# A DMA-fed prediction kernel: weights packed beside the samples, three slots, a loop on TensorE, squared factors made per group, a new order at the end

## The chip, the cores and the metric

The kernel runs on one core of a Trainium2 chip. The metric is the device time in microseconds (us) of one execution; lower is better. A core has TensorE (PE in the profile, with its weight loads as PEld), VectorE (DVE), ScalarE (ACT), GpSimd (POOL) and SyncE (SP, which here only issues DMAs), and 16 DMA engines that bring data from HBM.

## The reference

512 samples `x` with 12,500 features each go through a factorization machine and a small network on the same 16 embeddings:

```python
x_reg = input_data @ W_lin.T + b_lin                  # 512 x 1
emb = input_data @ factors                            # 512 x 16
sum_squared = jnp.square(emb.sum(axis=1))
squared_sum = (jnp.square(input_data) @ jnp.square(factors)).sum(axis=1)
h = jax.nn.relu(emb @ W1.T + b1)                      # 128 wide
h = jax.nn.relu(h @ W2.T + b2)                        # 64 wide
dnn_out = h @ W3.T + b3
x = x_reg + 0.5 * (sum_squared - squared_sum)[:, None] + dnn_out
x = 0.5 + jax.nn.sigmoid(x) * 5.0
```

All values are 32-bit floats. `x` has 25.6 MB, `factors` and `W_lin` together 0.85 MB; everything else is small.

## The kernel before, in words

The host transposes `x`, so that features lie on the partitions: 98 chunks of 128 features (the last has 84), each 128 x 512. Eight chunks form a group of 2 MB; ten groups go through the four slots of `x`. SP issues each group's DMA once the group four before it has been used (`groups_used`, line 156). The remaining chunks come in seven transfers of 4, 4, 2, 2, 2, 2 and 1 chunks into a buffer of their own, `xt`, with no wait, and the 84-row chunk `xs` comes at the start, behind the weights.

All weights (`w`, 17 columns for each chunk: 16 factors and the linear weight) come in one DMA at the start. From them VectorE makes -0.5 times the squared factors (`fsq`, line 216) and sums them over the 16 embeddings (`g`, line 219), one column for each chunk.

For each group TensorE multiplies 17 weight columns with `x` into `emb` (line 288) while ACT and DVE each square one half of the group (lines 184 and 213); then it multiplies the one column `g` with the squares into `sqs` (line 291). A chunk's result goes to one of four groups of 32 PSUM partitions (`QUAD`), in turn, so that four matmuls run side by side. Each 32-bit matmul appears twice in the profile.

The order of the end is written out by hand. The squares of the last three transfers of the tail go directly into `fin`, the sum that ends in the sigmoid, by `row_product`: four products of 128 columns each, one for each quarter of the samples (8 matmul records). `fin` also takes the biases, `sqs`, the linear part and half the squared sum of embeddings. When `emb` is complete, ACT copies it in four quarters (line 194); TensorE makes the 128-wide layer (line 342), DVE and ACT apply relu to two quarters each, TensorE makes the 64-wide layer (line 347) and the last products, ACT the sigmoid (line 208), DVE the scaling (line 247), and SP stores the result (line 163). The whole program is unrolled: TensorE has 526 matmul and 526 weight load records.

Of the kernel before, what the change touches and what calls it, by code (L numbers as in the profile page):

```python
# [14 lines left out]
E = 16  # L28
H1, H2 = 128, 64
QUAD = 32  # L30
TILES = P // QUAD
HALF = B // 2
BLOCK = B // TILES
# [4 lines left out]
SHORT = CHUNKS - 1  # L38
GROUP = 2 * TILES
RING = 4  # L40
SLOTS = 2
GROUPS = 10
HEAD = GROUPS * GROUP
TAIL = (4, 4, 2, 2, 2, 2, 1)
DIRECT = len(TAIL) - 3
TAIL_CHUNKS = sum(TAIL)
assert HEAD + TAIL_CHUNKS == SHORT
# [5 lines left out]
C_B1 = C_W3 + 2  # L53
C_B2 = C_B1 + 1
C_BIAS = C_B2 + 1
C_LIN = C_BIAS + 1
# [4 lines left out]


def build(nc, weights, x_groups, x_tail, x_short, params, out):
    with ExitStack() as ctx:
# [9 lines left out]
        x = sb("x", [P, RING, GROUP * B])  # L74
        sq = sb("sq", [P, SLOTS, GROUP * B])
        xt = sb("xt", [P, TAIL_CHUNKS * B])
        sqt = sb("sqt", [P, TAIL_CHUNKS * B])
        xs = sb("xs", [P, B])
        sqs_of_short = sb("sqs_of_short", [P, B])
        w = sb("w", [P, CHUNKS, W])  # L80
        fsq = sb("fsq", [P, CHUNKS, E])
        g = sb("g", [P, CHUNKS])
        par = sb("par", [P, C_ALL])
        zeros = sb("zeros", [P, B], BF16)
# [5 lines left out]
        ones = sb("ones", [P, BLOCK])  # L90
# [10 lines left out]
        w_loaded = sem("w_loaded")  # L101
        loaded = [sem(f"loaded{r}") for r in range(RING)]
        tail_loaded = [sem(f"tail_loaded{t}") for t in range(len(TAIL))]
        par_loaded = sem("par_loaded")
        short_loaded = sem("short_loaded")
        zeros_set = sem("zeros_set")
        short_squared = sem("short_squared")
        groups_used = sem("groups_used")
        act_squared = sem("act_squared")
        dve_squared = sem("dve_squared")  # L110
        fsq_done = sem("fsq_done")
        g_done = sem("g_done")
        emb_done = sem("emb_done")
        sqs_done = sem("sqs_done")
        emb_copied = sem("emb_copied")
        sqs_copied = sem("sqs_copied")
        h1_done = sem("h1_done")
# [3 lines left out]
        ones_set = sem("ones_set")  # L121
# [6 lines left out]

        tail = [(t, sum(TAIL[:t]), n) for t, n in enumerate(TAIL)]

        def h1_of(q):

            return h1[q][:, 0:BLOCK], h1_sb[:, q * BLOCK:(q + 1) * BLOCK]
# [7 lines left out]
        b1 = par[:, C_B1:C_B1 + 1]  # L143
# [6 lines left out]
        @block.sync  # L150
        def _(sp):
            sp.dma_start(w[:, :, :], weights).then_inc(w_loaded, 16)  # L152
            sp.dma_start(xs[0:LAST_ROWS, :], x_short).then_inc(short_loaded, 16)  # L153
            for k in range(GROUPS):
                if k >= RING:
                    sp.wait_ge(groups_used, k - RING + 1)
                sp.dma_start(x[:, k % RING, :], x_groups[k]).then_inc(loaded[k % RING], 16)  # L157
                if k == 0:
                    sp.dma_start(par[:, :], params).then_inc(par_loaded, 16)  # L159
            for t, c, n in tail:  # L160
                sp.dma_start(xt[:, c * B:(c + n) * B], x_tail[:, c * B:(c + n) * B]).then_inc(tail_loaded[t], 16)
            sp.wait_ge(y_done, 1)
            sp.dma_start(out.rearrange("(q b) -> q b", b=BLOCK), y[::QUAD, :]).then_inc(stored, 16)
            sp.wait_ge(stored, 16)

        @block.gpsimd
        def _(pool):

            nc.gpsimd.memset(zeros[:, :], 0.0).then_inc(zeros_set, 1)  # L169
            nc.gpsimd.memset(ones[:, :], 1.0).then_inc(ones_set, 1)  # L170

        @block.scalar
        def _(act):

            nc.scalar.activation(warm[:, :], nc.const_aps.tensor(0.0, (P, 1), F32), ACT.Sigmoid)  # L175


            act.wait_ge(short_loaded, 16)
            nc.scalar.activation(sqs_of_short[0:LAST_ROWS, :], xs[0:LAST_ROWS, :], ACT.Square).then_inc(short_squared, 1)  # L179
            for k in range(GROUPS):  # L180
                act.wait_ge(loaded[k % RING], 16 * (k // RING + 1))
                if k >= SLOTS:
                    act.wait_ge(groups_used, k - SLOTS + 1)
                nc.scalar.activation(sq[:, k % SLOTS, 0:GROUP * B // 2], x[:, k % RING, 0:GROUP * B // 2],  # L184
                                     ACT.Square).then_inc(act_squared, 1)
            for t, c, n in tail:
                act.wait_ge(tail_loaded[t], 16)
                half = slice(c * B, c * B + n * HALF)
                nc.scalar.activation(sqt[:, half], xt[:, half], ACT.Square).then_inc(act_squared, 1)  # L189

            act.wait_ge(emb_done, 1)
            for q in range(TILES):
                cols = slice(q * BLOCK, (q + 1) * BLOCK)
                nc.scalar.copy(emb_sb[:, cols], emb[:, cols]).then_inc(emb_copied, 1)
            act.wait_ge(par_loaded, 16)

            for q in range(1, TILES, 2):
                act.wait_ge(h1_done, q + 1)
                src, dst = h1_of(q)
                nc.scalar.activation(dst, src, ACT.Relu, bias=b1).then_inc(h1_relu[q], 1)  # L200
            act.wait_ge(sums_done, 1)
            nc.scalar.activation(s2[:, :], sums[:, 0:BLOCK], ACT.Square).then_inc(s2_done, 1)
            for q in range(1, TILES, 2):
# [7 lines left out]
        def _(dve):  # L211
            def square(dst, src, done):
                nc.vector.tensor_tensor(dst, src, src, ALU.mult).then_inc(done, 1)  # L213

            dve.wait_ge(w_loaded, 16)
            nc.vector.scalar_tensor_tensor(out=fsq[:, :, :], in0=w[:, :, 0:E], scalar=-0.5, in1=w[:, :, 0:E],  # L216
                                           op0=ALU.mult, op1=ALU.mult).then_inc(fsq_done, 1)
            dve.wait_ge(fsq_done, 1)
            nc.vector.tensor_reduce(g[:, :], fsq[:, :, :], AX_X, ALU.add).then_inc(g_done, 1)  # L219

            for k in range(GROUPS):
                dve.wait_ge(loaded[k % RING], 16 * (k // RING + 1))
                if k >= SLOTS:
                    dve.wait_ge(groups_used, k - SLOTS + 1)
                square(sq[:, k % SLOTS, GROUP * B // 2:], x[:, k % RING, GROUP * B // 2:], dve_squared)
            for t, c, n in tail:
                dve.wait_ge(tail_loaded[t], 16)
                half = slice(c * B + n * HALF, (c + n) * B)
                square(sqt[:, half], xt[:, half], dve_squared)
                if t == DIRECT:  # L230
                    dve.wait_ge(sqs_done, 1)
                    nc.vector.tensor_copy(sqs_sb[:, :], sqs[:, :]).then_inc(sqs_copied, 1)
            dve.wait_ge(par_loaded, 16)

            def relu(tiles, b, done):
                src, dst = tiles
                nc.vector.tensor_scalar(dst, src, b, 0.0, ALU.add, ALU.max).then_inc(done, 1)  # L237


            for q in range(0, TILES, 2):  # L240
                dve.wait_ge(h1_done, q + 1)
                relu(h1_of(q), b1, h1_relu[q])
            for q in range(0, TILES, 2):
                dve.wait_ge(h2_done, q + 1)
                relu(h2_of(q), b2(q), h2_relu)
# [4 lines left out]
        def _(pe):  # L250
# [3 lines left out]
            pe.wait_ge(zeros_set, 1)  # L254

            for acc in (emb, sqs):
                for q in range(TILES):
                    nc.tensor.matmul(acc[QUAD * q:QUAD * (q + 1), :], zeros[:, 0:QUAD], zeros[:, :],  # L258
                                     start=True, stop=True)
# [3 lines left out]
            def products(acc, lhs, width, data, n):  # L263

                pieces = max(1, TILES // n)
                step = B // pieces
                for c in range(n):
                    for k in range(pieces):
                        q = QUAD * ((c * pieces + k) % TILES)
                        last = add(acc[q:q + width, k * step:(k + 1) * step], lhs(c),  # L270
                                   data[:, c * B + k * step:c * B + (k + 1) * step])
                return last

            def factors(first):
                return lambda c: w[:, first + c, :]

            def sums_of_squares(first):
                return lambda c: g[:, first + c:first + c + 1]

            pe.wait_ge(w_loaded, 16)  # L280
            pe.wait_ge(short_loaded, 16)
            add(emb[0:W, :], w[0:LAST_ROWS, SHORT, :], xs[0:LAST_ROWS, :])
            pe.wait_ge(g_done, 1)
            pe.wait_ge(short_squared, 1)
# [112 lines left out]
```

## Time and profile before

| | |
|---|---|
| median of 3 runs | 76.85 us (76.62 to 76.99) |
| profiled execution, its own time | 76.86 us |
| its span, first to last instruction | 75.1 us |
| TensorE busy | 56.0 us (75%) |
| VectorE busy | 34.2 us (46%) |
| ScalarE busy | 29.0 us (39%) |
| moved by DMA | 26.63 MB, mean 355 GB/s |
| mean granted TensorE clock | 0.973 of full speed |

Busy shares are means over a span with a start, a long even middle and an end; busy TensorE records overlap, so they say little about what limits it. The profiled execution's time is 1.8 us more than its span.

### The profile page before, as it was taken

Reading aid. Unit: us, or ns where it says so; the run is one execution under the profiler, and the core shown is the slowest. Engines: PE = TensorE matmul, PEld = TensorE weight load, DVE = VectorE, ACT = ScalarE, POOL = GpSimd, SP = SyncE. Lnnn points to the kernel's source line nnn. Section 1 sums busy time; section 2 is a strip of 40 time slices with the busy share of each in tenths; the row PEclk is TensorE's granted clock in tenths of the full one; section 3 lists DMA queues with packets and bytes.
Section 4 is the critical chain, followed back from the end, with each engine's and each line's share of the span. In section 5 each row is a group of like instructions: output and inputs, shape, how many; then the busy total and the mean of one; then the engine's idle time right before and its main releaser. Section 6 shows DMA issues by size and latency. Waiting matters only on the chain.

```text
span 75.1 us, 1196 instructions
## 1 busy us (share of the span) xinstructions
PE 56.0 (75%) x526; PEld 13.8 (18%) x526; DVE 34.2 (46%) x25; ACT 29.0 (39%) x30; POOL 0.9 (1%) x6
## 2 busy tenths in 40 slices
PE   3404599968967797359998679776986799999950
PEld 0000002201111011012121111111111132356720
DVE  0009909229066092056092380741915948565340
ACT  6103009028064090054090360721905737556640
POOL 4000000000000000000000000000000000000000
PEclk9999999999999999995699999999999999999998
DMA  2798999999999999999999999999999999810000
GB/s 32 273 423 359 428 449 436 419 419 419 419 419 428 445 445 419 463 419 419 419 419 436 419 419 410 419 428 428 428 423 419 402 408 408 311 47 0 9 0 1
DMA packets 2846, 26.63 MB, mean 355 GB/s; under 512 B 322, under 2 KB 454, under 8 KB 1306
## 3 DMA queue, kind: packets, MB, share of 16 engines
q1 hardware_dynamic: 2842, 26.56, 85.2%
q8 instruction: 4, 0.07, 0.4%
HBM read 26.56 MB, written 0.00 MB: 354 GB/s over the span
## 4 chain that ended last, share of the span: by engine, by line
DMA 61%; PE 22%; DVE 10%; SPq 3%; issue 1%; ACT 0%
DMA x<-x_groups 61%; PE sqs L252 11%; DVE sq L213 9%; PE emb L252 5%; PE fin L252 3%; PE h L342 1%; SPq L159 1%; SPq L153 1%; SPq L152 1%; PE emb L347 0%; SPq L157 0%; PE sums L252 0%; ACT sig L208 0%; DVE y L247 0%; PE h L347 0%
## 5 line engine op out<-in xcount | busy, mean ns | idle before, releaser
L213 DVE TENSOR_TENSOR sq<-x 128x2048 f32<-128x2048 f32 x10 | 22.9, 2293 | 27.2 <-DMA x<-x_groups 27.2
L184 ACT ACTIVATE sq<-x 128x2048 f32<-128x2048 f32 x10 | 19.2, 1917 | 32.8 <-DMA x<-x_groups 32.8
L252 PE MATMUL emb<-x,w 128*17 128x512 f32 x160 | 20.9, 643 | 6.4 <-DMA x<-x_groups 6.4
L252 PE MATMUL sqs<-sq,g 128*1 128x512 f32 x160 | 19.7, 611 | 3.8 <-DVE sq L213 3.8
L252 PEld LDWEIGHTS emb<-x,w 128*17 128x17 f32 x160 | 3.9, 100 | 23.4 <-DMA x<-x_groups 16.2
L252 PEld LDWEIGHTS sqs<-sq,g 128*1 128x1 f32 x160 | 3.7, 84 | 20.1 <-ACT sq L184 12.8
L213 DVE TENSOR_TENSOR sqt<-xt 128x512 f32<-128x512 f32 (+2 forms) x7 | 5.5, 804 | 2.7 <-DMA xt<-x_tail 2.6
L189 ACT ACTIVATE sqt<-xt 128x512 f32<-128x512 f32 (+2 forms) x7 | 5.1, 724 | 4.1 <-DMA xt<-x_tail 4.1
L252 PE MATMUL emb<-xs,w 84*17 84x512 f32 x2 | 1.9, 1036 | 4.0 <-DMA xs<-x_short 4.0
L252 PE MATMUL emb<-xt,w 128*17 128x256 f32 (+2 forms) x56 | 4.8, 425 | 0.0
L216 DVE SCALAR_TENSOR_TENSOR fsq<-w 128x1568 f32<-128x1568 f32 x1 | 1.8, 1793 | 5.8 <-DMA w<-weights 5.8
L252 PE MATMUL sqs<-sqt,g 128*1 128x512 f32 (+1 forms) x32 | 3.3, 486 | 0.0
L252 PE MATMUL sqs<-sqs_of_short,g 84*1 84x512 f32 x2 | 1.9, 1035 | 0.9 <-DVE g L219 0.9
L179 ACT ACTIVATE sqs_of_short<-xs 84x512 f32<-84x512 f32 x1 | 0.6, 632 | 4.3 <-DMA xs<-x_short 4.3
L252 PEld LDWEIGHTS emb<-xt,w 128*17 128x17 f32 x56 | 1.6, 98 | 1.9 <-issue 1.3
L219 DVE TENSOR_REDUCE g<-fsq 128x98 f32<-128x1568 f32 x1 | 1.8, 1786 | 0.0
L237 DVE TENSOR_SCALAR h_sb<-h,par 128x128 f32<-128x128 f32 (+1 forms) x3 | 1.0, 345 | 1.4 <-PE h L342 1.4
L258 PE MATMUL emb<-zeros 128*32 128x512 bf16 x4 | 0.6, 608 | 1.3 <-POOL zeros L169 1.3
L175 ACT ACT_TABLE_LOAD x1 | 1.3, 1283 | 0.7 <-PEq L391 0.7
L252 PE MATMUL fin<-sqt,g 128*1 128x128 f32 x40 | 1.5, 272 | 0.0
L342 PE MATMUL h<-emb_sb,par 128*128 128x128 f32 x8 | 1.2, 288 | 0.0
L252 PEld LDWEIGHTS sqs<-sqt,g 128*1 128x1 f32 x32 | 0.8, 84 | 1.7 <-issue 1.3
(43 smaller groups left out, 13.8 us busy)
## 6 DMA issues: line engine op xcount, KB each, us to landing
x<-x_groups SPq DMA_DIRECT2D x10, 2048.0 KB, 16.7
xt<-x_tail SPq DMA_DIRECT2D x2, 1024.0 KB, 18.3
xt<-x_tail SPq DMA_DIRECT2D x4, 512.0 KB, 21.3
w<-weights SPq DMA_DIRECT2D x1, 833.0 KB, 5.0
xt<-x_tail SPq DMA_DIRECT2D x1, 256.0 KB, 22.6
xs<-x_short SPq DMA_DIRECT2D x1, 168.0 KB
par<-params SPq DMA_DIRECT2D x1, 102.0 KB, 9.5
out<-y SPq DMA_DIRECT2D x1, 2.0 KB
```

Of the source, the lines that this page charges most:

```text
L152: sp.dma_start(w[:, :, :], weights).then_inc(w_loaded, 16)
L153: sp.dma_start(xs[0:LAST_ROWS, :], x_short).then_inc(short_loaded, 16)
L159: sp.dma_start(par[:, :], params).then_inc(par_loaded, 16)
L175: nc.scalar.activation(warm[:, :], nc.const_aps.tensor(0.0, (P, 1), F32), ACT.Sigmoid)
L184: nc.scalar.activation(sq[:, k % SLOTS, 0:GROUP * B // 2], x[:, k % RING, 0:GROUP * B // 2], ACT.Square).then_inc(act_squared, 1)
L189: nc.scalar.activation(sqt[:, half], xt[:, half], ACT.Square).then_inc(act_squared, 1)
L213: nc.vector.tensor_tensor(dst, src, src, ALU.mult).then_inc(done, 1)
L216: nc.vector.scalar_tensor_tensor(out=fsq[:, :, :], in0=w[:, :, 0:E], scalar=-0.5, in1=w[:, :, 0:E], op0=ALU.mult, op1=ALU.mult).then_inc(f ...
L219: nc.vector.tensor_reduce(g[:, :], fsq[:, :, :], AX_X, ALU.add).then_inc(g_done, 1)
L237: nc.vector.tensor_scalar(dst, src, b, 0.0, ALU.add, ALU.max).then_inc(done, 1)
L252: return nc.tensor.matmul(acc, weights, data, start=False, stop=True, skip_group_check=True)
L342: nc.tensor.matmul(h1_of(q)[0], par[:, C_W1:C_W1 + H1], emb_sb[:, q * BLOCK:(q + 1) * BLOCK], start=True, stop=True).then_inc(h1_done, 1)
```

## The change

1. **Weights ride with the samples.** The host puts each chunk's 17 weight columns behind the sample columns of its group, so that one row of a DMA holds 4 x 512 sample values and 4 x 17 weights (8,464 bytes). The DMA of all weights is gone.
2. **Smaller groups, fewer slots.** 24 groups of 4 chunks (1,058 KB each) go through three slots; the last two chunks (128 and 84 rows) come as two small transfers with their weights, `end0` and `end1`. SP waits, before it refills a slot, until `emb`'s products and both squares of the group that lay there are done.
3. **Squared factors for each group.** DVE makes -0.5 times the squared factors of a group (64 columns) before its half of the squares. TensorE multiplies 16 columns of them with the squares, so `sqs` has 16 rows in each quarter; their sum is made in the last step, by a column of ones. Only the last group and the two end chunks still use summed columns `g`.
4. **TensorE loops.** Seven laps of three groups run in a hardware loop with semaphore counts from registers; the last three groups are unrolled.
5. **Biases.** `b1`, `b_lin` and `b3` enter by two rows of ones that the clearing matmuls leave in `emb`.
6. **Order of the end.** The last group's squares and those of the two end chunks all go into `fin`, placed between the steps of the network; `sqs` is copied by DVE after the end chunks' work and enters `fin` late; DVE takes quarters 0 and 1 of the relus, ACT 2 and 3.

The diff, cut to the new code:

```diff
+GROUP = TILES
+XW = GROUP * B
+ROW = XW + GROUP * W
+RING = 3
+LAPS = 7
+LOOPED = LAPS * RING
+GROUPS = LOOPED + RING
+ENDS = (P, LAST_ROWS)
+SQUARES = ((0, XW // 2), (XW // 2, XW))
...
         def _(sp):
+            for n in range(GROUPS):
+                if n >= RING:
+                    sp.wait_ge(embedded, n - RING + 1)
+                    sp.wait_ge(act_squared, n - RING + 1)
+                    sp.wait_ge(dve_squared, n - RING + 1)
+                sp.dma_start(xw[:, n % RING, :], groups[n]).then_inc(loaded[n % RING], 16)
+                if n == RING - 1:
                     sp.dma_start(par[:, :], params).then_inc(par_loaded, 16)
+            for t, end in enumerate((end0, end1)):
+                sp.dma_start(xe[0:ENDS[t], t, :], end).then_inc(end_loaded[t], 16)
...
         def _(act):
+            a, b = SQUARES[0]
+            for n in range(GROUPS):
+                r = n % RING
+                act.wait_ge(loaded[r], 16 * (n // RING + 1))
+                if n >= RING:
+                    act.wait_ge(squares_used, n - RING + 1)
+                nc.scalar.activation(sq[:, r, a:b], xw[:, r, a:b], ACT.Square).then_inc(act_squared, 1)
+            for t, rows in enumerate(ENDS):
+                act.wait_ge(end_loaded[t], 16)
+                nc.scalar.activation(sqe[0:rows, t, 0:HALF], xe[0:rows, t, 0:HALF], ACT.Square).then_inc(act_squared, 1)
+            act.wait_ge(embedded, GROUPS + 2)
             for q in range(TILES):
+                nc.scalar.copy(emb_sb[:, quarter(q)], emb[:, quarter(q)]).then_inc(emb_copied[q], 1)
...
         def _(dve):
+            a, b = SQUARES[1]
+            for n in range(GROUPS):
+                r = n % RING
+                dve.wait_ge(loaded[r], 16 * (n // RING + 1))
+                if n >= RING:
+                    dve.wait_ge(squares_used, n - RING + 1)
+                slot = fsq[:, r, :].rearrange("p (c k) -> p c k", k=E)
+                factor_squares(slot, factors(r)).then_inc(fsq_done, 1)
+                square(sq[:, r, a:b], xw[:, r, a:b])
+            dve.wait_ge(fsq_done, GROUPS)
+            slot = fsq[:, (GROUPS - 1) % RING, :].rearrange("p (c k) -> p c k", k=E)
+            nc.vector.tensor_reduce(g[:, 0:GROUP], slot, AX_X, ALU.add).then_inc(g_done, 1)
+            for t, rows in enumerate(ENDS):
+                dve.wait_ge(end_loaded[t], 16)
+                factor_squares(fsqe[0:rows, t, :], xe[0:rows, t, B:B + E]).then_inc(fsq_done, 1)
+                square(sqe[0:rows, t, HALF:B], xe[0:rows, t, HALF:B])
+                dve.wait_ge(fsq_done, GROUPS + t + 1)
+                nc.vector.tensor_reduce(g[0:rows, GROUP + t:GROUP + t + 1], fsqe[0:rows, t, :],
+                                        AX_X, ALU.add).then_inc(g_done, 1)
+            dve.wait_ge(squares_used, GROUPS - 1)
+            nc.vector.tensor_copy(sqs_sb[:, :], sqs[:, :]).then_inc(sqs_copied, 1)
+            for q in (0, 1):
+                dve.wait_ge(h1_done, q + 1)
+                nc.vector.tensor_scalar(h1_sb[:, quarter(q)], h1[q][:, 0:BLOCK], 0.0, None, ALU.max).then_inc(h1_relu[q], 1)
...
         def _(pe):
+            def emb_products(r):
+                for c in range(GROUP):
+                    last = add(emb[QUAD * c:QUAD * c + W, :], xw[:, r, XW + c * W:XW + (c + 1) * W],
+                               xw[:, r, c * B:(c + 1) * B])
                 return last
+            def square_products(r):
+                for c in range(GROUP):
+                    last = add(sqs[QUAD * c:QUAD * c + E, :], fsq[:, r, c * E:(c + 1) * E],
+                               sq[:, r, c * B:(c + 1) * B])
+                return last
+            with pe.Fori(0, LAPS) as lap:
+                for r in range(RING):
+                    n = lap * RING + r
+                    pe.wait_ge(loaded[r], (lap + 1) * 16)
+                    emb_products(r).then_inc(embedded, 1)
+                    pe.wait_ge(act_squared, n + 1)
+                    pe.wait_ge(dve_squared, n + 1)
+                    square_products(r).then_inc(squares_used, 1)
...
+            for t, rows in enumerate(ENDS):
+                pe.wait_ge(end_loaded[t], 16)
+                by_quarters(emb, W, xe[:, t, B:B + W], xe[:, t, 0:B], rows).then_inc(embedded, 1)
...
+            group_squares(0)
+            group_squares(1)
+            pe.wait_ge(par_loaded, 16)
             for q in range(TILES):
+                pe.wait_ge(emb_copied[q], 1)
+                nc.tensor.matmul(h1[q][:, 0:BLOCK], par[:, C_W1:C_W1 + H1], emb_sb[:, quarter(q)],
+                                 start=True, stop=True).then_inc(h1_done, 1)
+            row_product(sums, lambda q: column(C_FAC), quarters(emb_sb)).then_inc(sums_done, 1)
+            group_squares(2)
+            for q in range(TILES):
+                if q == 2:
+                    group_squares(3)
                 pe.wait_ge(h1_relu[q], 1)
+                nc.tensor.matmul(h2_of(q)[0], par[:, C_W2:C_W2 + H2], h1_sb[:, quarter(q)],
+                                 start=True, stop=True).then_inc(h2_done, 1)
+            row_product(fin, lambda q: column(C_LIN), quarters(emb_sb))
+            for t, rows in enumerate(ENDS):
                 pe.wait_ge(act_squared, GROUPS + t + 1)
                 pe.wait_ge(dve_squared, GROUPS + t + 1)
+                pe.wait_ge(g_done, t + 2)
+                end_squares(sqe[:, t, :], GROUP + t, rows)
             pe.wait_ge(sqs_copied, 1)
+            row_product(fin, lambda q: column(C_SQ), quarters(sqs_sb))
```

## Rows read from the trace of the kernel before

**Rows 1.** The page: span, busy us and counts of engines, slices (tenths).

```profile
span 75.1 us, 1196 instructions
...
PE 56.0 (75%) x526; PEld 13.8 (18%) x526; DVE 34.2 (46%) x25; ACT 29.0 (39%) x30; POOL 0.9 (1%) x6
...
DMA  2798999999999999999999999999999999810000
```

**Rows 2.** The chain that ended last, in order: start us, us, what.

```profile
57.25 2.30 DVE sq L213
...
61.58 0.22 PE fin L252 x8
61.80 0.86 PE emb L252 x8
...
68.82 0.66 PE fin L252 x24
```

**Rows 3.** Timeline of ACT: start us, us, what, idle before and its releaser.

```profile
26.28 1.92 ACT L184 ACTIVATE sq<-x 128x2048 f32<-128x2048 f32 x1 [2.98 <-DMA x<-x_groups]
32.74 1.92 ACT L184 ACTIVATE sq<-x 128x2048 f32<-128x2048 f32 x1 [4.54 <-DMA x<-x_groups]
...
57.24 1.92 ACT L184 ACTIVATE sq<-x 128x2048 f32<-128x2048 f32 x1 [3.00 <-DMA x<-x_groups]
59.73 1.06 ACT L189 ACTIVATE sqt<-xt 128x1024 f32<-128x1024 f32 x1 [0.56 <-DMA xt<-x_tail]
...
64.78 0.63 ACT L189 ACTIVATE sqt<-xt 128x512 f32<-128x512 f32 x1 [0.65 <-DMA xt<-x_tail]
66.04 0.63 ACT L189 ACTIVATE sqt<-xt 128x512 f32<-128x512 f32 x1 [0.63 <-DMA xt<-x_tail]
67.25 1.04 ACT L189 ACTIVATE sqt<-xt 128x512 f32<-128x512 f32 x2 [0.58 <-DMA xt<-x_tail]
```

**Rows 4.** DMA by queue, 27 to 29 us: packets, MB, share of 16 engines.

```profile
q8 instruction: 1, 0.02, 3.5%
```

**Rows 5.** Windows: length, busy (PE, PEld, DVE, ACT, POOL), PE clock, DMA share, GB/s.

```profile
1.60:1.80 0.20, 0.20 (x8) 0.00 (x0) 0.00 (x0) 0.20 (x1) 0.00 (x0) 1.00 0.97 133
...
30.63:32.76 2.13, 0.00 (x0) 0.00 (x1) 0.02 (x1) 0.02 (x1) 0.00 (x0) 1.00 1.01 431
32.76:36.50 3.74, 3.74 (x24) 0.90 (x28) 2.27 (x1) 1.90 (x1) 0.00 (x0) 0.60 0.99 420
...
65.25:65.50 0.25, 0.25 (x11) 0.12 (x7) 0.22 (x1) 0.16 (x1) 0.00 (x0) 1.00 0.20 74
```

**Rows 6.** Timeline of the start (columns as in rows 3).

```profile
0.74 0.39 SPq L152 DMA_DIRECT2D w<-weights  x1
...
5.79 1.79 DVE L216 SCALAR_TENSOR_TENSOR fsq<-w 128x1568 f32<-128x1568 f32 x1 [5.79 <-DMA w<-weights]
6.54 0.63 ACT L179 ACTIVATE sqs_of_short<-xs 84x512 f32<-84x512 f32 x1 [4.31 <-DMA xs<-x_short]
```

**Rows 7.** Groups by line and form, 57 to 76 us: busy, mean ns of one.

```profile
L213 DVE TENSOR_TENSOR sqt<-xt 128x1024 f32<-128x1024 f32 x2 | 2.5, 1226 | 1.4 <-DMA xt<-x_tail 1.4
...
L189 ACT ACTIVATE sqt<-xt 128x256 f32<-128x256 f32 x1 | 0.4, 421 | 0.0
L213 DVE TENSOR_TENSOR sqt<-xt 128x256 f32<-128x256 f32 x1 | 0.4, 418 | 0.0
```

**Rows 8.** Timeline of the end (columns as in rows 3).

```profile
67.03 0.69 DVE L232 COPY sqs_sb<-sqs 128x512 f32<-128x512 f32 x1 [0.29 <-PE sqs L252]
...
67.64 1.02 DVE L213 TENSOR_TENSOR sqt<-xt 128x512 f32<-128x512 f32 x2
...
68.89 0.77 ACT L194 COPY emb_sb<-emb 128x128 f32<-128x128 f32 x4 [0.60 <-PE emb L252]
...
70.01 0.72 DVE L237 TENSOR_SCALAR h_sb<-h,par 128x128 f32<-128x128 f32 x2 [1.35 <-PE h L342]
...
72.47 0.28 ACT L208 ACTIVATE sig<-fin 128x128 f32<-128x128 f32 x1 [0.52 <-PE fin L252]
```

More of the change, by code:

```diff
@@ L60, with build @@
 C_ALL = C_HALF + TILES
-def build(nc, weights, x_groups, x_tail, x_short, params, out):
+ONE_LIN, ONE = 30, 31
+def build(nc, groups, end0, end1, params, out):
     with ExitStack() as ctx:
@@ L198, in _ @@
+            for q in (2, 3):
                 act.wait_ge(h1_done, q + 1)
[L199 to L200 removed]
+                nc.scalar.activation(h1_sb[:, quarter(q)], h1[q][:, 0:BLOCK], ACT.Relu).then_inc(h1_relu[q], 1)
             act.wait_ge(sums_done, 1)
             nc.scalar.activation(s2[:, :], sums[:, 0:BLOCK], ACT.Square).then_inc(s2_done, 1)
[L203 removed]
+            act.wait_ge(par_loaded, 16)
@@ L204, in _ @@
+            for q in (2, 3):
                 act.wait_ge(h2_done, q + 1)
@@ L221, in _ @@
[L221 to L232, printed above, removed]
@@ L233, in _, with factor_squares @@
-            dve.wait_ge(par_loaded, 16)
[L235 to L243, printed above, removed]
+            def factor_squares(dst, f):
+                return nc.vector.scalar_tensor_tensor(out=dst, in0=f, scalar=-0.5, in1=f, op0=ALU.mult, op1=ALU.mult)
@@ L252, in add @@
                 return nc.tensor.matmul(acc, weights, data, start=False, stop=True, skip_group_check=True)
-            pe.wait_ge(zeros_set, 1)
+            pe.wait_ge(inits_set, 3)
             for acc in (emb, sqs):
-                for q in range(TILES):
-                    nc.tensor.matmul(acc[QUAD * q:QUAD * (q + 1), :], zeros[:, 0:QUAD], zeros[:, :],
-                                     start=True, stop=True)
+                nc.tensor.matmul(acc[:, :], pick[:, :], ones[:, :], start=True, stop=True)
@@ L260, in _ @@
             for acc in (sums, fin):
                 nc.tensor.matmul(acc[:, 0:BLOCK], zeros[:, 0:P], zeros[:, 0:BLOCK], start=True, stop=True)
[L263 to L271, printed above, removed]
-                return last
@@ L274, in factors @@
[L274 to L282, printed above, removed]
-            pe.wait_ge(g_done, 1)
-            pe.wait_ge(short_squared, 1)
-            add(sqs[0:1, :], g[0:LAST_ROWS, SHORT:SHORT + 1], sqs_of_short[0:LAST_ROWS, :])
@@ L286, in _ @@
-            for k in range(GROUPS):
-                pe.wait_ge(loaded[k % RING], 16 * (k // RING + 1))
-                products(emb, factors(k * GROUP), W, x[:, k % RING, :], GROUP)
-                pe.wait_ge(act_squared, k + 1)
-                pe.wait_ge(dve_squared, k + 1)
-                products(sqs, sums_of_squares(k * GROUP), 1, sq[:, k % SLOTS, :], GROUP).then_inc(groups_used, 1)
-            def row_product(acc, column, data):
-                for q in range(TILES):
-                    last = add(acc[QUAD * q:QUAD * q + 1, 0:BLOCK], column(q), data(q))
-                return last
@@ new lines, in column, with by_quarters, row_product @@
+            def column(c):
+                return par[:, c:c + 1]
+            def by_quarters(acc, width, weights, data, rows=P):
+                for q in range(TILES):
+                    last = add(acc[QUAD * q:QUAD * q + width, quarter(q)], weights[0:rows, :], data[0:rows, quarter(q)])
+                return last
+            def row_product(acc, weights, data):
+                for q in range(TILES):
+                    last = add(acc[QUAD * q:QUAD * q + 1, 0:BLOCK], weights(q), data(q))
+                return last
@@ new lines, in end_squares, with group_squares @@
+            def end_squares(squares, k, rows=P):
+                row_product(fin, lambda q: g[0:rows, k:k + 1], lambda q: squares[0:rows, quarter(q)])
+            def group_squares(c):
+                end_squares(sq[:, (GROUPS - 1) % RING, c * B:(c + 1) * B], c)
+            pe.wait_ge(act_squared, GROUPS)
+            pe.wait_ge(dve_squared, GROUPS)
+            pe.wait_ge(g_done, 1)
+            group_squares(0)
+            group_squares(1)
+            pe.wait_ge(par_loaded, 16)
+            for q in range(TILES):
+                pe.wait_ge(emb_copied[q], 1)
+                nc.tensor.matmul(h1[q][:, 0:BLOCK], par[:, C_W1:C_W1 + H1], emb_sb[:, quarter(q)],
+                                 start=True, stop=True).then_inc(h1_done, 1)
@@ L312, in tail_square_products @@
+            for t, rows in enumerate(ENDS):
                 pe.wait_ge(act_squared, GROUPS + t + 1)
                 pe.wait_ge(dve_squared, GROUPS + t + 1)
-                if t < DIRECT:
-                    return products(sqs, sums_of_squares(HEAD + c), 1, sqt[:, c * B:(c + n) * B], n)
-                for k in range(c, c + n):
-                    last = row_product(fin, lambda q: g[:, HEAD + k:HEAD + k + 1],
-                                       lambda q: sqt[:, k * B + q * BLOCK:k * B + (q + 1) * BLOCK])
@@ L333, in _ @@
-            row_product(fin, lambda q: par_column(C_SQ), block_of(sqs_sb))
-            tail_products(len(TAIL) - 2)
-            tail_products(len(TAIL) - 1).then_inc(emb_done, 1)
-            tail_square_products(len(TAIL) - 2)
-            tail_square_products(len(TAIL) - 1)
-            for q in range(TILES):
-                pe.wait_ge(emb_copied, q + 1)
-                nc.tensor.matmul(h1_of(q)[0], par[:, C_W1:C_W1 + H1], emb_sb[:, q * BLOCK:(q + 1) * BLOCK],
-                                 start=True, stop=True).then_inc(h1_done, 1)
@@ L344, in _ @@
-            row_product(sums, lambda q: par_column(C_FAC), block_of(emb_sb)).then_inc(sums_done, 1)
-            for q in range(TILES):
-                pe.wait_ge(h1_relu[q], 1)
-                nc.tensor.matmul(h2_of(q)[0], par[:, C_W2:C_W2 + H2], h1_of(q)[1],
-                                 start=True, stop=True).then_inc(h2_done, 1)
-            row_product(fin, lambda q: par_column(C_LIN), block_of(emb_sb))
+                pe.wait_ge(g_done, t + 2)
+                end_squares(sqe[:, t, :], GROUP + t, rows)
```

174 lines of the change are left out of this document (61 added, 113 removed).

## The prediction

> **What bounds the kernel now.** I read the page's slices first, then the chain that ended last, the landings, and the end. The slices of DMA show full from about 4 to 64 us of the 75.1 us span [rows 1]: the middle is bound by transfers. The landings are read off ACT, which squares each group as it lands. From 32.74 to 57.24 us five groups of 2,048 KB land, one each 4.90 us; the group before took 6.46 us (26.28 to 32.74) with no less moved per second [rows 3, 5]. What stands there is one packet of code: its queue has 3.5% of 16 engines for 2 us, that is 1.12 us of one DMA engine [rows 4]. A transfer has landed when its slowest engine is done, so this one landed 6.46 - 4.90 = 1.56 us late, and the following spacings of 4.90 show that the delay was never regained. At the end most engines run dry by 65.25 us, where the DMA share is 0.20, but the last full transfer lands at 67.25 [rows 3, 5].
>
> From 57.25 us on, however, the chain no longer runs through DMA: it waits for DVE's squares of the last big group and then stays on TensorE until 69.48 us (68.82 + 0.66) [rows 2]. So the end has two clocks that finish nearly together, the late transfers and a TensorE that is working off the last 2 MB group and 17 chunks in small pieces. From the copy of `emb` at 68.89 to the sigmoid at 72.47 it is 3.58 us, and from there to the end of the span 2.6 [rows 1, 8].
>
> **The change, part by part. The start.** The weights landed at 5.79 us [rows 6]. The factor squares and sums (1.79 us each) stood before 11.33 us, when the first group landed, so removing them saves nothing by itself. Now the first transfer is group 0. A transfer's spacing is linear in its size: 4.90 us for 2,048 KB, 2.49 for 1,024 KB (57.24 to 59.73), 1.26 for 512 KB (64.78 to 66.04) [rows 3]. The first two give 2.41 us for 1,024 KB and 0.08 fixed; the third would be 1.29, near enough. Group 0 has 225 KB more than the 833 KB of weights: 5.79 + 0.53 = 6.32 us.
>
> **The middle.** One of the 24 groups (1,058 KB) takes 0.08 + 2.49 = 2.57 us. 23 more make 59.1, and the parameters between them 0.08 + 0.24 = 0.32. Group 23 lands at T = 6.32 + 59.1 + 0.32 = 65.75 us, if nothing delays a transfer. The rows of 8,464 bytes were never moved in this trace; a cost of nothing is the lower bound, and the 0.03 us by which the linear rule missed 512 KB, 23 times, is 0.7 us as the upper. I take nothing, since 6,664-byte weight rows and the larger ones lie on both sides of it.
>
> The code delay should go. TensorE has 1,052 matmul and weight load records in the kernel before [rows 1], of which the 21 looped groups now need only the 96 of one lap; the unrolled rest has some 420, most of it after T. So I take no delay; the other bound is 1.56 us, once.
>
> Work within 2.57 us: DVE makes factor squares of 64 columns. 1,568 columns took 1.79 us, and 1,024 columns of squares 1.23 against 0.42 for 256, so 0.16 us is fixed and 64 columns cost 0.22 [rows 6, 7]. With the half of squares that is 1.45 us. ACT has 1.06 [rows 3]. TensorE has two sets of eight matmuls of 0.86 each [rows 2], 1.72 us; the width of 16 instead of 1 column does not change it (17-column products cost the same 0.86). All hidden under the transfer. The free 0.85 us also hides the loop's register and jump instructions, which the trace does not have; above 0.85 us a group they would set the pace.
>
> Three slots: SP can refill once DVE is done, 1.45 us after a landing, behind three waits in its queue; the next landings queue behind that issue. From the first issue at 0.74 us to the first data at 1.6 it is some 0.9 us [rows 5, 6]. New data flows 2.4 to 3 us after a landing, and the two other slots hold 5.1 us of transfers. So nothing is lost; the margin is over 2 us, and it covers a TensorE at its lower clock at the start (two sets at twice 0.86).
>
> **The end**, from T on. `end0` (265 KB) lands at T + 0.70 and `end1` (174 KB) at T + 1.19; the 168 KB of `xs` took 0.75 instead of 0.49 [rows 6], which would make it 1.45. ACT then squares 0.42 us [rows 7], and TensorE needs about 0.46 for `emb`'s last eight matmuls, so the copies begin at T + 1.68. In the kernel before the first relu began 1.12 us after that (70.01) [rows 8]: TensorE could start it at T + 2.8.
>
> But DVE is now late. It has behind T: 0.22 + 1.23 for the last group, a sum 0.22, for each end chunk 0.17 + 0.42 + 0.17 (16 columns cost 0.17), and the copy of `sqs`, 0.69 [rows 6 to 8]: 3.88 us. Where operations stand ready, the next starts before the last has ended (67.64, while the copy runs from 67.03 to 67.72) [rows 8], 0.08 for each of nine pairs. So relu 0 begins at T + 3.2 with overlap, T + 3.9 without. I take 3.2. From there to the sigmoid the kernel before took 72.47 - 70.01 = 2.46 us. Five row products are new in that stretch (two of the last group's squares, two end chunks, `sqs`), 0.22 each [rows 2]: +1.10. The sums over `emb` and one of these products, about 0.55, are done while TensorE waits for DVE. The sigmoid begins at T + 3.2 + 2.46 + 1.10 - 0.55 = T + 6.2, the span ends 2.6 later: T + 8.8 = 74.55 us. With the 1.76 us of the profiled execution outside its span (76.86 - 75.1) that is 76.3 us. The median before, 76.85, is within 0.01 of the profiled 76.86.
>
> So the sum says: some 1.5 us of late landing goes, and about 1 us of it is given back by an end whose chain after the last data is longer (T + 1.19 to T + 8.8, 7.6 us, all of it uncovered, where 7.8 us lay behind 67.25 before with the last squares inside). The clearing matmuls and biases cost nothing, since the first data comes at 6.3 us.
>
> **A rule that speaks against it.** The row shows that a code packet can delay a landing by 1.56 us [rows 3, 4], and that TensorE did not stop for it. The Trainium skill, "Runtime: NRT & Kernel Launch", section Instruction fetch mechanics, says that fetching is sequential, in blocks of 256 instructions, and that a taken jump whose target is not in the two blocks held forces a fetch before execution goes on. By that rule a lap of 96 matmul and load instructions, which begins near the program's start, stays inside and costs nothing; no run here has shown a jump. If a jump did fetch, the time would be that of rival 2 below.
>
> **Rivals.** (1) *No change: the end eats it all.* DVE's small operations depend on semaphores and do not overlap: relu 0 at T + 3.9, the sum 77.0 us. For it: two of the sums wait for a semaphore of the operation before. Against: those operations are done one operation earlier. Unaligned rows (up to 0.7) would give the same time.
>
> (2) *Slower: the loop loads code.* If the jump back, or the exit, makes the sequencer fetch blocks while groups land, one of 16 engines falls behind as before: T + 1.56, 77.9 us. It decides against the change from a delay of 0.9 us on. For it: the only big loss in the present middle is of this kind. Against: a lap is 96 records, and the fetch at 27 us before came after some 250 (28 at the start and three and a half groups of 64).
>
> (3) *Slower: TensorE or the slots set the pace.* Each tenth of a us above 2.57 costs 2.3 us. It needs over 0.85 us of loop work per group, or the lower clock throughout (3.44 us per group, 0.87 x 23 = 20 us). For it: after 2.13 us without a matmul the granted clock was down, 0.60 over the next 3.74 us, between the levels of 1.2 and 2.4 GHz [rows 5]. Against: with gaps of under 0.9 us (1.72 of 2.57 busy) TensorE is as busy as now, 3.44 of 4.90, at the full clock. A pace of 2.7 would give 79.3 us.
>
> **How the numbers follow.** The forecast, 76.3 us, has a chance of 0.53; its own range is 75.4 to 77.0, from T (0.4 either way in the start and the rows) and the end (0.5 either way). Rival 1 has 0.25, rival 2 0.14, rival 3 0.08. Within 0.5%, which is about what a measurement can tell from no change, means 76.47 to 77.23. The forecast gives 0.45 faster and 0.08 same; rival 1 gives 0.04, 0.15 and 0.06; rivals 2 and 3 are slower but for 0.02. Sum: faster 0.49, same 0.25, slower 0.26. The range goes from 75.3, under which I leave 0.07, to 78.0, which takes in rivals 1 and 2 and leaves out rival 3.
>
> **What would show it.** In the profile of the changed kernel: ACT's landings every 2.57 us from 6.3 us to 65.75, with no spacing that is longer by 1.5; fewer than four code packets; TensorE's waits before `emb` put down to DMA, not to its own issue; SP's issues a slot ahead of need; the `emb` copies 1.7 us after the last group's landing; relu 0 waiting for DVE, not for TensorE; the sigmoid 6.2 us after T. The prediction is wrong if the spacing is not 2.57 (rows or slots), if a code packet stands before 65 us, or if DVE's string of small operations takes more than 3.9 us.

## The result and the profile after

The changed kernel took 85.02 us (median of four runs, 84.23 to 85.74) where the kernel before, run beside it, took 76.73 (76.35 to 76.99): ratio 1.105, with a 95% interval of 1.095 to 1.115. The forecast of 76.3 us and its range of 75.3 to 78.0 were both wrong. Times here are medians of all runs, while ratios use a kernel's fast runs alone (those within 1.5% of its fastest), so the two can differ by up to 0.7%. The profiled execution below is the longest of the four: 85.74 us, 0.7 above the median.

The page of the changed kernel, as in [rows 1], with the row of GB/s under that of DMA and two queues of code packets:

```profile
span 84.0 us, 1295 instructions
...
PE 58.5 (70%) x500; PEld 12.1 (14%) x500; DVE 35.8 (43%) x61; ACT 30.0 (36%) x38; POOL 1.8 (2%) x9
...
DMA  2899999999999999899999999798999999710000
GB/s 36 323 428 444 376 387 403 302 395 391 379 335 383 403 387 339 294 403 391 411 327 355 436 415 375 266 387 250 371 399 363 407 407 395 262 36 0 0 0 5
...
q8 instruction: 1, 0.02, 0.1%
q14 instruction: 2, 0.02, 0.1%
```

DMA looks as full as before, but the bytes do not: slices of 250 to 340 GB/s stand among those of 400. The share counts the time that packets take, not their speed, so it can stay near 1 while the transfers slow down. TensorE now loads one packet of code, and DVE, with 61 operations instead of 25, has a queue of code packets (which engine q14 serves is shown by an experiment below).

The timeline of ACT, as in [rows 3], gives the landings (T is that of the last full group, 23):

```profile
18.06 1.06 ACT L163 ACTIVATE sq<-xw 128x1024 f32<-128x1024 f32 x1 [2.27 <-DMA xw<-groups]
20.61 1.07 ACT L163 ACTIVATE sq<-xw 128x1024 f32<-128x1024 f32 x1 [1.50 <-DMA xw<-groups]
23.18 1.06 ACT L163 ACTIVATE sq<-xw 128x1024 f32<-128x1024 f32 x1 [1.50 <-DMA xw<-groups]
26.79 1.06 ACT L163 ACTIVATE sq<-xw 128x1024 f32<-128x1024 f32 x1 [2.55 <-DMA xw<-groups]
...
74.59 1.06 ACT L163 ACTIVATE sq<-xw 128x1024 f32<-128x1024 f32 x1 [2.31 <-DMA xw<-groups]
...
76.19 0.77 ACT L170 COPY emb_sb<-emb 128x128 f32<-128x128 f32 x4
...
81.04 0.28 ACT L182 ACTIVATE sig<-fin 128x128 f32<-128x128 f32 x1 [0.65 <-PE fin L228]
```

Two spacings are 2.55 and 2.57, as forecast, and the third is 3.61. Ten of the 23 spacings are long (2.94 to 4.50 us), one or two in each turn through the three slots, and T is 74.59 instead of 65.75. No code packet lies before 68 us, so code did not make them. The windows of the last two of these spacings, and of the middle (columns as in [rows 5]):

```profile
20.61:23.18 2.57, 2.11 (x17) 0.29 (x16) 1.36 (x3) 1.07 (x2) 0.00 (x0) 1.00 1.03 392
23.18:26.79 3.61, 2.10 (x16) 0.29 (x16) 1.36 (x3) 1.06 (x2) 0.00 (x0) 1.00 0.98 352
5.83:65.71 59.88, 44.66 (x320) 7.00 (x320) 27.21 (x41) 21.18 (x21) 0.00 (x0) 0.97 0.98 371
```

No engine worked longer in the long spacing than in the short one, TensorE's clock was granted in full in both, and TensorE was busy 44.66 of 59.88 us. (Over the middle the clock was 0.97; two other executions had it in full throughout and still took 84.91 and 85.13 us.) So neither an engine nor the clock sets the pace; the bytes came more slowly. The chain that ended last shows what the transfers waited for:

```profile
0.75 5.06 DMA xw<-groups
...
18.06 0.04 DVE fsq L187
...
18.20 1.23 DVE sq L190
...
19.45 0.03 SPq L135
...
19.50 7.26 DMA xw<-groups
26.76 0.02 issue
26.79 0.04 DVE fsq L187
...
57.60 8.09 DMA xw<-groups
...
67.16 7.41 DMA xw<-groups
```

From 18.06 us on it is a circle: a group lands, DVE squares it, SP issues the slot's next group 1.44 us after the landing (19.50), and that one lands 7.26 us later. One turn is 8.7 us, while three groups at 2.57 take 7.71. In a turn that costs nothing the refill would land 7.71 - 1.44 = 6.27 us after its issue. The median over all issues is 7.2, and the pieces in the chain from 19.50 on are 7.04 to 8.09.

### The profile page after: what moved, and what is told of

It reads as the page before. It is cut to its first block, busy times and chain, and to the rows that moved or that the text cites. A ratio compares the mean times of both kernels' runs of the same rounds, so it can differ in the third digit from the quotient of the medians.

```text
span 84.0 us, 1295 instructions
## 1 busy us (share of the span) xinstructions
PE 58.5 (70%) x500; PEld 12.1 (14%) x500; DVE 35.8 (43%) x61; ACT 30.0 (36%) x38; POOL 1.8 (2%) x9
## 4 chain that ended last, share of the span: by engine, by line
DMA 68%; PE 15%; DVE 11%; issue 2%; ACT 0%; SPq 0%
DMA xw<-groups 68%; DVE sq L190 10%; PE emb L228 6%; PE sqs L228 3%; PE fin L228 3%; PE h L301 1%; PE h L309 0%; PE emb L309 0%; PE sums L228 0%; ACT sig L182 0%; DVE y L223 0%; DVE fsq L187 0%; SPq L135 0%
## 5 line engine op out<-in xcount | busy, mean ns | idle before, releaser
L163 ACT ACTIVATE sq<-xw 128x1024 f32<-128x1024 f32 x24 | 25.4, 1059 | 48.0 <-DMA xw<-groups 46.5
L228 PE MATMUL emb<-xw 128*17 128x512 f32 x192 | 27.8, 652 | 12.2 <-DMA xw<-groups 12.0
L228 PE MATMUL sqs<-sq,fsq 128*16 128x512 f32 x184 | 26.1, 640 | 7.8 <-DVE sq L190 7.8
L190 DVE TENSOR_TENSOR sq<-xw 128x1024 f32<-128x1024 f32 x24 | 29.2, 1218 | 0.0
L187 DVE SCALAR_TENSOR_TENSOR fsq<-xw 128x64 f32<-128x64 f32 x24 | 5.4, 225 | 43.3 <-DMA xw<-groups 43.3
L228 PEld LDWEIGHTS emb<-xw 128*17 128x17 f32 x192 | 3.8, 100 | 34.1 <-DMA xw<-groups 31.8
L228 PEld LDWEIGHTS sqs<-sq,fsq 128*16 128x16 f32 x184 | 4.2, 99 | 29.3 <-ACT sq L163 27.2
L228 PE MATMUL fin<-sq,g 128*1 128x128 f32 x32 | 1.4, 271 | 0.1
L301 PEld LDWEIGHTS h<-emb_sb,par 128*128 128x128 f32 x8 | 1.0, 191 | 0.2 <-issue 0.2
L190 DVE TENSOR_TENSOR sqe<-xe 128x256 f32<-128x256 f32 (+1 forms) x2 | 0.8, 414 | 0.0
```

Of the source, the lines that this page charges most:

```text
L163: nc.scalar.activation(sq[:, r, a:b], xw[:, r, a:b], ACT.Square).then_inc(act_squared, 1)
L187: return nc.vector.scalar_tensor_tensor(out=dst, in0=f, scalar=-0.5, in1=f, op0=ALU.mult, op1=ALU.mult)
L190: nc.vector.tensor_tensor(dst, src, src, ALU.mult).then_inc(dve_squared, 1)
L228: return nc.tensor.matmul(acc, weights, data, start=False, stop=True, skip_group_check=True)
L301: nc.tensor.matmul(h1[q][:, 0:BLOCK], par[:, C_W1:C_W1 + H1], emb_sb[:, quarter(q)], start=True, stop=True).then_inc(h1_done, 1)
```

## The experiments

Ratios are to the kernel before, run beside each.

**A fourth slot, a sixth, and no loop.** Three theories were open: the slots, the loop, and the long rows. `ring4` has four slots and five laps, so that only the number of slots and what follows from it changes. `ring6` has six slots and three laps; `unrolled` keeps three and writes TensorE's laps out.

```diff
-RING = 3
-LAPS = 7
+RING = 4
+LAPS = 5
```
```diff
-            with pe.Fori(0, LAPS) as lap:
+            for lap in range(LAPS):
```

> The changed kernel with four slots in place of three (five laps of four groups, four groups unrolled); nothing else. Theory A (refilling a slot takes too long): a slot is refilled 1.45 us after its landing and the first data comes some 4 us after the issue while other transfers run, so two transfers of 2.57 us do not cover it and three do; landings every 2.57 us, 76 to 78 us in all. Theory B (rows of 8,464 bytes or the number of transfers cost more by themselves): the slots don't matter, 84 to 86 us. Theory C (the loop on TensorE releases late): also 83 to 86 us.

> The changed kernel with six slots (three laps of six groups, six unrolled). Theory A: five transfers cover a refill by far, so 75.5 to 77.5 us, at most 1 us less than with four slots. Theory B: 84 to 86 us. Theory C: fewer jumps, 82 to 85 us.

> The changed kernel with its seven laps written out, three slots as they are. Theory A: 84 to 86 us, and one or two more code packets. Theory B: 84 to 86 us. Theory C: the long gaps between landings go, 76 to 78 us.

`ring4` took 77.31 us (ratio 1.011, 1.004 to 1.017), `ring6` 77.65 (1.015, 1.008 to 1.021), `unrolled` 83.51 (1.083, 1.071 to 1.096). The fourth slot gives back 7.7 of the 8.3 us that the change had lost; a fifth and sixth give nothing more. Two windows of `ring4`, from the first landing to that of group 21, and on to group 22:

```profile
5.71:59.77 54.06, 45.58 (x336) 6.79 (x336) 28.58 (x42) 22.23 (x21) 0.00 (x0) 1.00 1.01 424
59.77:63.21 3.44, 2.11 (x17) 0.29 (x16) 1.36 (x2) 1.06 (x1) 0.00 (x0) 1.00 1.02 421
```

424 GB/s instead of 371, with the same rows of 8,464 bytes and the same loop. So neither of these was the cause; `unrolled` says the same of the loop, since without it the three slots stay slow. But the last landings of `ring4` are still late:

```profile
57.21 1.06 ACT L163 ACTIVATE sq<-xw 128x1024 f32<-128x1024 f32 x1 [1.50 <-DMA xw<-groups]
59.77 1.06 ACT L163 ACTIVATE sq<-xw 128x1024 f32<-128x1024 f32 x1 [1.51 <-DMA xw<-groups]
63.21 1.06 ACT L163 ACTIVATE sq<-xw 128x1024 f32<-128x1024 f32 x1 [2.38 <-DMA xw<-groups]
66.57 1.06 ACT L163 ACTIVATE sq<-xw 128x1024 f32<-128x1024 f32 x1 [2.30 <-DMA xw<-groups]
```

The spacings 3.44 and 3.36 put T at 66.57, which is 1.66 us later than two spacings of 2.57 from 59.77. Here the bytes flow on (421 GB/s in the second window above), and yet the group is late: the sign of one engine behind the others, as in [rows 3, 5]. Two code packets lie there, and none from 0 to 61 us. In `ring4`'s DMA by queue, from 61 to 65 and from 65 to 68 us:

```profile
q14 instruction: 1, 0.01, 0.5%
...
q8 instruction: 1, 0.02, 2.3%
```

**Three slots in the kernel before.** Is it the number of slots, or the time that they hold? Its slots have 2,048 KB, 4.90 us each.

```diff
-RING = 4
+RING = 3
```

> The kernel before with three slots of 2 MB in place of four. A slot is released there only 4.3 us after its landing, but the two other slots hold 9.8 us of transfers. Theory A: time counts, not the number of slots, 76.3 to 77.5 us, no change. If three slots in themselves were the fault, it would lose several us here too.

76.64 us, ratio 0.999 (0.994 to 1.004): no change. Three slots are enough where two of them hold 9.8 us of transfers, and were not where they hold 5.1.

**The refill later and earlier.** If the circle is the cause, the moment of release sets the time. `release_late` (three slots) makes SP wait for the products of the squares too; `half_squares` (three slots) has ACT and DVE square one chunk each instead of two, and TensorE use each of these two twice, so that half of the squares is left out and the refill can go out earlier.

```diff
                     sp.wait_ge(dve_squared, n - RING + 1)
+                    sp.wait_ge(squares_used, n - RING + 1)
```
```diff
-SQUARES = ((0, XW // 2), (XW // 2, XW))
+SQUARES = ((0, B), (2 * B, 3 * B))
...
-                               sq[:, r, c * B:(c + 1) * B])
+                               sq[:, r, c // 2 * 2 * B:(c // 2 * 2 + 1) * B])
...
```

> The changed kernel, three slots; SP also waits for TensorE's products with the squares of the group that lay in the slot, so each refill is issued some 1 us later (2.4 us after the landing in place of 1.45). If the time from a landing to its slot's next data binds (theory A), each third landing moves by about that much: 7 to 8 laps times 0.9, 6 to 8 us more, 90 to 93 us. If the refill has slack and the loss has another cause (theory B), no change: 84 to 86 us.

> The changed kernel, three slots; ACT and DVE each square only 512 of their 1,024 columns, and TensorE multiplies the squared half twice (half of the squares is left out; its own work is the same). The refill is issued 1.1 us after a landing, when TensorE's products with the samples are done, in place of 1.45. Theory A: 0.35 us for each of 7 to 8 laps, 2 to 3.5 us less, 81 to 83 us. Theory B: at most the 0.5 us of DVE's and ACT's shorter work at the end, 84 to 85 us.

`release_late` took 87.49 us (76.66 for the kernel before beside it), 2.5 more than the changed kernel. Its four runs are far apart (85.77 to 88.74), and the lower two lie only some 1.4 us above 84.91, the middle of the changed kernel's lower three. SP's waits in it:

```profile
SPq L136 <- PE sqs L229: 26.7, 21, 2.3
```

Once DVE was done, 21 refills waited another 1.27 us on average. If that passed in full into each of the seven turns, it would be 8.9 us; so the direction is as expected, the size is not. `half_squares` took 79.74 (1.033, 1.026 to 1.040), better than expected. Its chain, and its windows early and late:

```profile
20.77 1.10 PE emb L228 x8
...
21.88 7.55 DMA xw<-groups
...
45.34 1.10 PE emb L228 x8
...
46.45 6.54 DMA xw<-groups
```
```profile
5.68:29.46 23.78, 18.11 (x128) 3.04 (x128) 6.62 (x17) 5.05 (x9) 0.00 (x0) 1.00 1.00 389
42.75:65.87 23.12, 18.05 (x144) 2.63 (x144) 7.45 (x19) 5.70 (x10) 0.00 (x0) 1.00 1.01 425
```

The refill goes out 1.10 us after the landing, and in the same execution it is first late (7.55, 389 GB/s) and then just in time (6.54 of the 6.61 that are free: 7.71 - 1.10; 425 GB/s). So an earlier refill helps, but it is not a fixed time from issue to landing that decides. `release_late` itself shows this, in its timelines of ACT and of SP:

```profile
61.24 1.06 ACT L164 ACTIVATE sq<-xw 128x1024 f32<-128x1024 f32 x1 [1.70 <-DMA xw<-groups]
63.77 1.06 ACT L164 ACTIVATE sq<-xw 128x1024 f32<-128x1024 f32 x1 [1.47 <-DMA xw<-groups]
66.30 1.06 ACT L164 ACTIVATE sq<-xw 128x1024 f32<-128x1024 f32 x1 [1.47 <-DMA xw<-groups]
68.87 1.06 ACT L164 ACTIVATE sq<-xw 128x1024 f32<-128x1024 f32 x1 [1.51 <-PE sqs L229]
```
```profile
63.91 0.33 SPq L137 DMA_DIRECT2D xw<-groups  x1
```

The refill issued at 63.91, 2.67 us after its slot's landing (61.24), landed 4.96 us later, and the three spacings from 61.24 to 68.87 are 2.53 to 2.57: full pace with refills that went out only 2.5 us ahead of need (two slots hold 2 x 2.57 = 5.14; 5.14 - 2.67). In the changed kernel refills 3.7 us ahead of need (5.14 - 1.44) came late in turn after turn. The trace shows one thing that differs. It has sixteen updates of the semaphore of each group's transfer, as many as there are DMA engines, and the last of them lets ACT, DVE and TensorE start. In `ring4` the sixteen lie within 0.4 us from 5 to 60 us, and so they do for the refill issued at 63.91 above. In the changed kernel they are spread over 1.1 to 3.7 us from the first refill on: in the turn shown there (issue 19.50) the first came 4.94 us after the issue, well within the 6.27 that are free, and the last 7.26.

**TensorE's code, or whose.** What is left over the forecast with four slots is the late end. `ring4_unrolled` writes TensorE's laps out with four slots. `ring4_short` tests the theory that TensorE's packet near 66 us is the cause: groups 20 to 22 multiply one of four chunks only (three quarters of their products are left out), so that TensorE has less code before T.

```diff
...
-                emb_products(r).then_inc(embedded, 1)
+                emb_products(r, GROUP if n == GROUPS - 1 else 1).then_inc(embedded, 1)
...
-                    square_products(r).then_inc(squares_used, 1)
+                    square_products(r, 1).then_inc(squares_used, 1)
```

> Four slots and the laps written out: what the loop is worth once the slots don't bind. With the loop two code packets came near the end and group 23 landed 1.7 us later than even spacing would have it. If code packets cost a landing 1.56 us once each on different engines, as in the kernel before, then two in the middle in place of one at the end change little: 77 to 78 us, the landings late by 1.5 us from about 30 us on. If the loop saved what I took it to save, this one is 1.5 us slower than with the loop: 78.5 to 79.

> Four slots, the loop, and in the unrolled groups 20 to 22 only one of the four chunks is multiplied (work is left out, 72 TensorE instructions fewer). DMA, ACT and DVE do the same as with four slots. If the code packet of TensorE at 65.7 us is what makes group 23 land late, it now comes behind the last landing and group 23 lands 0.8 us earlier, about 65.8 in place of 66.6, the whole 76.2 to 76.8 us. If the code packet doesn't matter, as with four slots, 77.0 to 77.6.

`ring4_unrolled` took 77.69 (1.013, 1.010 to 1.017). `ring4_short` took 77.02 (1.007, 1.003 to 1.010), and this theory fell: TensorE's packet now lies behind T, and the last two landings stayed late, by 1.14 us in all where `ring4` had 1.66. In its timeline of ACT, and its DMA by queue from 61 to 65 and from 67 to 68 us:

```profile
60.09 1.06 ACT L163 ACTIVATE sq<-xw 128x1024 f32<-128x1024 f32 x1 [1.50 <-PE sqs L228]
63.14 1.06 ACT L163 ACTIVATE sq<-xw 128x1024 f32<-128x1024 f32 x1 [2.00 <-DMA xw<-groups]
66.37 1.06 ACT L163 ACTIVATE sq<-xw 128x1024 f32<-128x1024 f32 x1 [2.17 <-DMA xw<-groups]
```
```profile
q14 instruction: 1, 0.01, 0.5%
...
q8 instruction: 1, 0.02, 7.8%
```

The packet of the other queue was still there. ACT and DVE are the engines whose programs the change had made longer. So each got its loop, all with four slots: DVE's groups 4 to 23 in five laps (`ring4_dveloop`), ACT's instead (`ring4_actloop`), both (`ring4_bothloops`), and DVE's with TensorE's laps written out (`ring4_dveloop_peflat`).

```diff
...
-            for n in range(GROUPS):
...
+            def group(r):
...
+            for r in range(RING):
+                dve.wait_ge(loaded[r], 16)
+                group(r)
+            with dve.Fori(0, LAPS) as lap:
+                for r in range(RING):
+                    dve.wait_ge(loaded[r], (lap + 2) * 16)
+                    dve.wait_ge(squares_used, lap * RING + r + 1)
+                    group(r)
```

> Four slots, and DVE's groups 4 to 23 in a hardware loop of five laps, as TensorE's; the work is the same. With four slots a code packet of 8 KB of another queue than TensorE's comes at 61.4 us, and groups 22 and 23 land 0.9 and 1.7 us late. If it is DVE's code and it makes them late, it goes, group 23 lands at 65.0 in place of 66.6 and the whole takes 75.4 to 76.2 us, under the kernel before. If it is ACT's code, or if the lateness is that of the small last transfers, no change: 77.0 to 77.6.

> Four slots, and ACT's groups 4 to 23 in a loop, DVE unrolled as it was. The mirror of the run with DVE's loop: if the 8 KB of code are ACT's, 75.4 to 76.2 us; if they are DVE's, 77.0 to 77.6 and the packet stays at 61.4.

> Four slots, loops on DVE and on ACT beside TensorE's. If only one of the two engines' code was late, this is like the better of the two single loops within 0.3 us: 75.4 to 76.2. Only TensorE's packet at 65.7 is left, on an engine that has little more to bring: if it still cost a landing, group 23 would be even and only the small last transfers late.

> Four slots, DVE's loop, TensorE written out: what the loop on TensorE is worth when DVE's code is out of the way. If a code packet in the middle delays all later landings (theory of the prediction), those at about 27 and 43 us leave group 23 1.0 to 1.6 us late, and it takes 76.5 to 77.6 us, 1.0 to 1.5 more than with DVE's loop alone. If only packets near the end count, the same as that one.

`ring4_dveloop` took 76.19 us (0.996, 0.993 to 0.999), `ring4_bothloops` 76.11 (0.996, 0.992 to 0.999), `ring4_actloop` 77.17 (1.008, 1.005 to 1.012). In the last the packet of q14 stayed; in the first two it is gone. So it is code of DVE, and it cost 77.31 - 76.19 = 1.1 us. The landings of `ring4_dveloop` are even to the end:

```profile
59.91 1.06 ACT L163 ACTIVATE sq<-xw 128x1024 f32<-128x1024 f32 x1 [1.50 <-DMA xw<-groups]
62.48 1.06 ACT L163 ACTIVATE sq<-xw 128x1024 f32<-128x1024 f32 x1 [1.51 <-DMA xw<-groups]
65.08 1.06 ACT L163 ACTIVATE sq<-xw 128x1024 f32<-128x1024 f32 x1 [1.53 <-DMA xw<-groups]
...
67.06 0.77 ACT L170 COPY emb_sb<-emb 128x128 f32<-128x128 f32 x4
...
71.70 0.28 ACT L182 ACTIVATE sig<-fin 128x128 f32<-128x128 f32 x1 [0.65 <-PE fin L233]
```

`ring4_dveloop_peflat` took 77.66 (1.015, 1.010 to 1.021): a packet of TensorE's code lies between 25 and 27 us, and in the timeline of ACT the spacing there is 3.89 instead of 2.57.

```profile
26.46 1.06 ACT L163 ACTIVATE sq<-xw 128x1024 f32<-128x1024 f32 x1 [1.50 <-DMA xw<-groups]
30.35 1.06 ACT L163 ACTIVATE sq<-xw 128x1024 f32<-128x1024 f32 x1 [2.83 <-DMA xw<-groups]
```

Its code has four packets on q8 (`ring4_dveloop` has two), so q8 is TensorE's queue, and none on q14. TensorE's loop is worth 77.66 - 76.19 = 1.5 us. With DVE's packet still there it was worth 0.4 (`ring4_unrolled`, 77.69, against 77.31): the delays of two packets do not add up.

## Why the prediction was wrong

**The step that failed** is that of the three slots: "From the first issue at 0.74 us to the first data at 1.6 it is some 0.9 us", "New data flows 2.4 to 3 us after a landing", "So nothing is lost; the margin is over 2 us". The 0.9 us was read at the start, where no transfer stood ahead, and only to the first data. The same rows had the time to the landing: the weights landed 5.05 us after their issue (5.79 - 0.74) [rows 6], 3.0 more than the 2.04 that the rule of sizes gives 833 KB. The first group of the changed kernel took 5.06, 2.5 more than its 2.57. By this the margin was 0.7 to 1.2 us (3.7 less 3.0 or 2.5). In the runs even that was gone: with the sixteen parts spread, the turn shown took 7.26 us from issue to landing where 6.27 were free, 1.0 too late instead of over 2 us early, and three slots in place of four cost 85.02 - 77.31 = 7.7 us. Rival 3 had named the slots, at a chance of 0.08, but its conditions were only loop work and the clock, and it was too cheap: its example was a pace of 2.7 us per group, 79.3 us, where 7.7 us over 23 groups are 0.33 each, a pace of 2.9.

The Trainium skill, "DMA: Bandwidth & Descriptors", section Anatomy of one DMA — SWDGE (gpsimd) path, gives one transfer a fixed 2.0 us beside its bytes at 436 GB/s, a fit made for another issuing path. By it a turn of one slot would be about 1.44 + 2.0 + 2.5 = 5.9 us (an estimate), also inside 7.71; the trace, with 8.7, does not agree, though the refill of `release_late` shown above, 4.96 us from issue to landing, comes near its 4.5.

**A second term was missed.** "The code delay should go" counted TensorE's instructions only. TensorE's share was right: 1.5 us by measurement, where 1.56 was taken. But DVE's program grew with the factor squares of each group, its own packet fell before T, and it took 1.1 us back. With three slots neither could be seen in the time. The count of TensorE's records was also off, without consequence: the unrolled rest executes 328 (2 x 500 - 7 x 96), not some 420.

**What held**, seen where both are repaired (`ring4_dveloop`): the spacing of 2.57 us, so the long rows cost nothing; T at 65.08 instead of 65.75, of which some 0.5 is the first landing (5.86 instead of 6.32: the 225 KB more than the weights, which landed at 5.79, took hardly more time); a loop without visible cost. TensorE was busy some 2.1 us of each 2.57, not 1.72, since the 0.86 of [rows 2] is a piece of a chain and a set of eight matmuls here takes 1.05; that still fits. In `ring4` the landings from 16.23 to 59.77 us are 2.56 apart while TensorE goes through its laps, and no code packet stands before 61 us, so the jump back fetched nothing that showed. With the Trainium skill, "Runtime: NRT & Kernel Launch", section Instruction fetch mechanics, by which only a target outside the blocks held forces a fetch, the trace agrees.

**The end** was nearly right. In the changed kernel the copies begin at T + 1.60 (forecast 1.68), the sigmoid at T + 6.45 (6.2), the span ends at T + 9.4 (8.8). Relu 0 follows DVE's string, with overlap, at T + 3.12 (3.2); in the timeline of DVE:

```profile
77.10 0.69 DVE L213 COPY sqs_sb<-sqs 128x512 f32<-128x512 f32 x1
77.71 0.48 DVE L216 TENSOR_SCALAR h_sb<-h 128x128 f32<-128x128 f32 x2
```

The sum of the repaired kernel is 65.08 + 9.2 + 1.9 = 76.2 us, close to the forecast 76.3 by luck in part, because an earlier T and a longer end cancel. So rival 1, an end that eats everything, does not hold there: 0.5 us of gain is left (ratio 0.996). It takes both repairs; with the fourth slot alone DVE's code eats the gain (77.31).

**What stays open.** That three slots lose the time, and that a later or earlier refill makes it more or less, is shown. Why the sixteen parts of a transfer drift apart there is not: it begins with the first refill, with no code packet near, and it can go back within one execution (in `half_squares` from 1.6 us to 1.0 near 42 us, in `release_late` to 0.4 at 69). That the spread makes the refills late, and not the other way round, is not shown either. A turn in the chain shown loses 1.0 us (8.70 against 7.71), and refills held 1.27 us longer cost only some 1.4 to 2.5 us in the whole kernel. Also open is how a code packet's delay grows: DVE's own took 0.3 us (0.5% of 16 engines for 4 us) and the next landing was 0.87 late.

## What to carry to other kernels

Price a refill from its issue to its landing, not to its first data, and from a stretch where transfers run; then ask how many us of transfers are queued when it is issued. Slots are counted in time, not in number, and the next transfer into a slot waits for the last part of the one before, which can come well behind the first. When work is split into more and smaller instructions, count the instructions of every engine: here code packets of TensorE and of DVE both delayed landings. Read GB/s beside the DMA share: a share near 1 stood at 352 GB/s and at 424.

## What the runs showed that was not expected

Three slots of 2,048 KB cost nothing (0.999), three of 1,058 KB cost 7.7 us against four. With three slots a refill of 1,058 KB took from under 5 (`release_late`) to 8.7 us (the changed kernel) from issue to landing. One code packet of DVE, 0.01 MB, cost 1.1 us of the whole kernel. Loops on TensorE and DVE showed no cost of their own: with both, and ACT's too, the kernel took 76.11 us, 0.4% under the kernel before and 8.9 us under the changed one.
